# The D term of a state-space scan moved to TensorE, its bank emptied by ScalarE, its clip made by GpSimd

### Which function is being tuned?

```python
deltaA = exp(delta[..., None] * A)                        # 256 channels x 16 states
deltaB_u = clip(delta[..., None] * B * xc[..., None], -10, 10)
h = clip(a_t * h + bu_t, -20, 20)                         # over time, per channel and state
y = einsum('bldn,bln->bld', hs, C)                        # sum over the 16 states
y = clip(y + xc * D_param, -50, 50)
y = y * silu(z)
out = einsum('bld,ed->ble', y, W_out)
```

### What was edited?

D becomes a diagonal matrix for each half of the channels, made once by GpSimd. TensorE multiplies it with x (`xc`) into `y_ps` as the first product of a half, and the sums of states are added to it. ScalarE copies the full bank to `y_a` (`take_y`), and GpSimd clips it there and then gates it. For the last half of the last chunk VectorE clips straight out of the bank and gates, as before.

```diff
--- before.py
+++ after.py
@@ -184,7 +184,8 @@
         bmax = sb("bmax", [P, CHUNKS, TPC])
         diag = ring[:, 4, :].rearrange("p (i t) -> p i t", i=TPC)
         bnd_a, bnd_b, bnd_h = ring[:, 5:7, :], ring[:, 7:9, :], ring[:, 9:11, :]
-        y_a, y_b = probs[:, 0, 0:2, :], probs[:, 0, 2:4, :]
+        y_a, y_b = probs[:, 0, 0:2, :], probs[:, 0, 2, :]
+        d_diag = probs[:, 1, 0, 0:DI].rearrange("p (h e) -> p h e", h=HALVES)
         bnd_c = sb("bnd_c", [P, HALVES])
         bnd_m = sb("bnd_m", [P, CHUNKS])
         over = sb("over", [P, 1])
@@ -258,6 +259,7 @@
             sem(n) for n in ("delta_ps", "dxc_in", "decay_done", "bu_done", "h_done", "hc_done", "hc_used"))
         y_done, yout_ps, fin_ps, stored = (sem(n) for n in ("y_done", "yout_ps", "fin_ps", "stored"))
         clip_done, carry_set, carry_done, y_sum, y_clip = (sem(n) for n in ("clip_done", "carry_set", "carry_done", "y_sum", "y_clip"))
+        d_ready = sem("d_ready")
         eps_set = sem("eps_set")
         masked = sem("masked")
         w_stat, w_centred, x_centred = sem("w_stat"), sem("w_centred"), sem("x_centred")
@@ -545,10 +547,19 @@
                 pool.wait_ge(bu_done, q + 1)
                 nc.gpsimd.tensor_scalar(b, b, 10.0, -10.0, ALU.min, ALU.max).then_inc(clip_done, 1)
 
+            pool.wait_ge(weights_in, 16 * N_WEIGHTS)
+            pool.wait_ge(pj_ps, CHUNKS)
+            for hf in range(HALVES):
+                nc.gpsimd.tensor_scalar(d_diag[:, hf, :], ident[:, :], d_par[:, hf:hf + 1], None,
+                                        ALU.mult).then_inc(d_ready, 1)
+
             def gate_y(c, hf):
                 now = sz[:, hf, CW * c:CW * (c + 1)]
-                pool.wait_ge(y_clip, 2 * c + hf + 1)
-                nc.gpsimd.tensor_tensor(now, y_b[:, hf, :], now, ALU.mult).then_inc(y_done, 1)
+                n = 2 * c + hf + 1
+                pool.wait_ge(y_sum, n)
+                nc.gpsimd.tensor_scalar(y_a[:, hf, :], y_a[:, hf, :], 50.0, -50.0, ALU.min, ALU.max).then_inc(y_clip, 1)
+                pool.wait_ge(y_clip, n)
+                nc.gpsimd.tensor_tensor(now, y_a[:, hf, :], now, ALU.mult).then_inc(y_done, 1)
 
             def add_normed(c, n, done):
                 xs = x[:, TPC * c:TPC * (c + 1), :]
@@ -942,11 +953,15 @@
 
                 if q % (PAIRS // HALVES) == 0 and q:
                     pe.wait_ge(y_sum, q // (PAIRS // HALVES))
+                if q % (PAIRS // HALVES) == 0:
+                    c, hf, _, _ = group_of(2 * q)
+                    pe.wait_ge(d_ready, HALVES)
+                    mm(y_ps, d_diag[:, hf, :], xc[:, hf, CW * c:CW * (c + 1)], start=True, stop=True)
                 pe.wait_ge(hc_done, q + 2)
                 for m in range(2 * q, 2 * q + 4):
                     _, _, blk, sub = group_of(m)
                     mm(y_ps[32 * blk:32 * blk + 32, :], gather[:, sub, :], hc_ring[m // 2 % NHC][:, m % 2, :],
-                       start=(sub == 0), stop=(sub == SUBS - 1), tile_position=(0, 32 * blk),
+                       start=False, stop=(sub == SUBS - 1), tile_position=(0, 32 * blk),
                        skip_group_check=True).then_inc(hc_used, 1)
 
 
@@ -1287,11 +1302,21 @@
                 act.wait_ge(h_done, 2 * (q + 1))
                 f(carry[:, r:r + 2], h_ring[q % NH][:, :, CW - 1], ACT.Copy).then_inc(carry_done, 1)
 
+            def take_y(c, hf):
+                act.wait_ge(hc_used, GROUPS * c + GROUPS // HALVES * (hf + 1))
+                if c:
+                    act.wait_ge(y_done, 2 * c + hf - 1)
+                f(y_a[:, hf, :], y_ps, ACT.Copy).then_inc(y_sum, 1)
+
             decay(0)
             for q in range(Q):
                 c, i = divmod(q, PAIRS)
                 if q + 1 < Q:
                     decay(q + 1)
+                if c and i == Y_AT:
+                    take_y(c - 1, 1)
+                if i == Y_AT + PAIRS // HALVES:
+                    take_y(c, 0)
                 if c:
                     finish_on_act(c - 1, i)
                 if c < CHUNKS - 1:
@@ -1618,20 +1643,14 @@
             def start_of(m):
                 return carry[:, m % GROUPS:m % GROUPS + 1]
 
-            def finish_y(c, hf):
-
-                t = slice(CW * c, CW * (c + 1))
-                n = 2 * c + hf
-                dve.wait_ge(hc_used, GROUPS * c + GROUPS // HALVES * (hf + 1))
-                v.scalar_tensor_tensor(y_a[:, hf, :], xc[:, hf, t], d_par[:, hf:hf + 1], y_ps,
-                                       ALU.mult, ALU.add).then_inc(y_sum, 1)
-                dve.wait_ge(y_sum, n + 1)
-                v.tensor_scalar(y_b[:, hf, :], y_a[:, hf, :], 50.0, -50.0, ALU.min, ALU.max).then_inc(y_clip, 1)
+            def last_clip():
+                dve.wait_ge(hc_used, GROUPS * CHUNKS)
+                v.tensor_scalar(y_b, y_ps, 50.0, -50.0, ALU.min, ALU.max).then_inc(y_clip, 1)
 
             def last_gate():
                 now = sz[:, 1, CW * (CHUNKS - 1):]
                 dve.wait_ge(y_clip, 2 * CHUNKS)
-                v.tensor_tensor(now, y_b[:, 1, :], now, ALU.mult).then_inc(y_done, 1)
+                v.tensor_tensor(now, y_b, now, ALU.mult).then_inc(y_done, 1)
 
             def last_weigh():
                 q = Q - 1
@@ -1653,15 +1672,11 @@
                     c, i = divmod(q, PAIRS)
                     if 2 <= q + 1 < Q:
                         scan_input(q + 1)
-                    if c and i == Y_AT:
-                        finish_y(c - 1, 1)
-                    if i == Y_AT + PAIRS // HALVES:
-                        finish_y(c, 0)
                     for m in (2 * q, 2 * q + 1):
                         ready_for_scan(m)
                         scan(m)
                 last_weigh()
-                finish_y(CHUNKS - 1, 1)
+                last_clip()
                 last_gate()
                 dve.wait_ge(rstd_of[5], CHUNKS)
                 last_add(5, x3_done)
```

### Where does the old version spend its time?

How to read it: one execution, slowest core, us unless ns; L and a number is a source line. 1 busy time by engine, 2 the same in 40 slices (tenths; PEclk the granted TensorE clock), 3 DMA queues, 4 the chain that set the end, 5 groups by cost and what they waited for, 6 DMA issues and landing times.

```text
span 916.7 us, 15979 instructions
## 1 busy us (share of the span) xinstructions
PE 708.0 (77%) x5896; PEld 274.8 (30%) x5896; DVE 720.3 (79%) x1031; ACT 522.0 (57%) x1188; POOL 338.7 (37%) x333
## 2 busy tenths in 40 slices
PE   0677788898999998999999788885666666667654
PEld 0443333333332333223333445542111221211212
DVE  7578877898899798998960254667999999999981
ACT  1522546776878787888889444454333453643533
POOL 9200222111011003011010411001989988988981
PEclk9955979999999899999989998876677777777775
DMA  4162123200200000000000000000000000000000
GB/s 114 48 113 48 47 27 81 27 2 6 33 2 2 2 1 3 2 2 2 2 2 2 1 4 23 27 26 26 0 1 0 1 1 12 1 13 0 1 12 13
DMA packets 20884, 16.71 MB, mean 18 GB/s; under 512 B 3983, under 2 KB 19524, under 8 KB 20804
## 3 DMA queue, kind: packets, MB, share of 16 engines
q1 hardware_dynamic: 20804, 15.67, 7.9%
HBM read 11.01 MB, written 4.46 MB: 17 GB/s over the span
## 4 chain that ended last, share of the span: by engine, by line
PE 38%; DVE 36%; issue 9%; ACT 7%; POOL 6%; DMA 2%; SPq 1%; DVEq 0%; ACTq 0%
DVE maxcol L1437 21%; PE bank L764 9%; DVE arena_v L1673 7%; PE bank L746 5%; PE bank L727 4%; PE bank L863 3%; PE bank L907 3%; POOL arena_v L546 2%; DVE arena_v L1524 2%; POOL arena_v L565 2%; PE bank L842 2%; DVE xn L1330 2%; DMA split_parts<-parts 2%; ACT probs L1202 1%; PE bank L733 1%
## 5 line engine op out<-in xcount | busy, mean ns | idle before, releaser
L1437 DVE TENSOR_REDUCE maxcol<-bank 128x2 f32<-128x1024 f32 (+3 forms) x320 | 322.7, 1060 | 48.4 <-PE bank L733 28.7
L1202 ACT ACTIVATE probs<-bank 128x512 f32<-128x512 f32 (+3 forms) x640 | 300.4, 536 | 86.4 <-PE bank L746 80.0
L531 POOL TENSOR_SCALAR_AFFINE_SELECT probs<-probs 128x256 f32<-128x256 f32 x128 | 52.0, 406 | 416.1 <-ACT probs L1202 415.9
L764 PE MATMUL bank<-probs,arena_v 128*32 128x256 f32 (+3 forms) x2560 | 189.9, 376 | 0.5 <-POOL probs L531 0.5
L907 PE MATMUL bank<-arena_k,sel 32*128 32x512 f32 x512 | 104.1, 867 | 91.7 <-DVE arena_v L1524 87.7
L1673 DVE TENSOR_TENSOR_SCAN arena_v<-bank,carry,arena_v 128x512 f32<-128x512 f32 x128 | 156.8, 1266 | 5.9 <-POOL arena_v L546 5.1
L565 POOL TENSOR_TENSOR arena_v<-arena_v,c_rep 128x1024 f32<-128x1024 f32 x63 | 148.1, 2351 | 18.7 <-DVE arena_v L1673 15.0
L1280 ACT ACTIVATE bank<-bank,neg_ag 128x512 f32<-128x512 f32 x128 | 79.2, 657 | 129.4 <-PE bank L907 129.3
L746 PE MATMUL bank<-arena_q,arena_k 51*128 51x512 bf16 (+3 forms) x640 | 132.5, 368 | 7.1 <-ACT probs L1202 7.0
L727 PE MATMUL bank<-arena_k,arena_q 48*128 48x512 bf16 (+3 forms) x640 | 123.2, 369 | 18.6 <-DVE maxcol L1437 15.3
L546 POOL TENSOR_SCALAR arena_v<-arena_v 128x1024 f32<-128x1024 f32 x64 | 67.3, 1052 | 81.0 <-DVE arena_v L1524 75.7
(11 more groups left out here) (219 smaller groups left out, 699.1 us busy)
## 6 DMA issues: line engine op xcount, KB each, us to landing
split_parts<-parts SPq DMA_DIRECT2D x8, 384.0 KB, 3.6
arena_q<-split_parts SPq DMA_DIRECT2D x48, 64.0 KB
arena_k<-split_parts SPq DMA_DIRECT2D x48, 64.0 KB
x<-in_L_attn_x SPq DMA_DIRECT2D x4, 256.0 KB, 3.2
arena_q<-maxT SPq DMA_DIRECT2D x64, 3.0 KB
parts<-bc_rows SPq DMA_DIRECT2D x4, 256.0 KB
c_rep<-bc_rows SPq DMA_DIRECT2D x4, 256.0 KB
out_x<-x SPq DMA_DIRECT2D x4, 256.0 KB, 2.3
```

The costliest lines, as they stand in the source:

```text
L764: ins = mm(pv_ps[32 * n:32 * n + 32, lo:hi], vaug[:, j, 4 * quad + n, :], probs[:, s % 3, n, lo:hi], start=(j == 0 and part == 0), stop=(j ...
L1202: f(probs[:, s_ % 3, n, q0:CW], st_bank[(4 * s_ + n) % 3][:, q0:CW], ACT.Exp, scale=DK ** -0.5).then_inc(exp_done, 1)
L1437: v.tensor_reduce(maxcol[:, w_ % 2, i, 2 * m:2 * m + 2, g], job_banks("piece", gp)[:, :, 0:w], AX.X, ALU.max).then_inc(scores_max, 1)
```

### What were the times without the change?

| | |
|---|---|
| median of three runs | 915.85 us |
| the profiled execution | 918.38 us, span 916.7 us |
| VectorE busy | 720.3 us (79%) |
| TensorE busy | 708.0 us (77%) |
| ScalarE busy | 522.0 us (57%) |
| GpSimd busy | 338.7 us (37%) |
| one scan, 128x512, VectorE (L1673) | 1.266 us, x128 |
| one input product, 128x1024, VectorE (L1524) | 1.225 us, x64 |
| one weighing, 128x1024, GpSimd (L565) | 2.351 us, x63 |
| one clip of the input, 128x1024, GpSimd (L546) | 1.052 us, x64 |

### Did it help?

Run time went down by 0.58%.

The changed kernel took 912.5 us, the median of 12 runs, against 916.93 us for the kernel before on the same chips: ratio 0.9942, 95% interval 0.9914 to 0.9970, a gain of 4.4 us by the medians. The forecast was 910 us with a range of 905 to 914.

A forecast was written before the change was run, and what follows sets the result against it. The prediction took GpSimd's room in the scan stage as the bound: 11.4 us of waits less 5.3 us for seven added clips gives a 6 us gain, the tail's share inside it, hence 910 us, range 905 to 914.

The forecast's parts named there:

- GpSimd's room, not VectorE's relief, sets the gain: Scan stage: GpSimd's waits for scans, 11.4 us of real room, limit the gain, not the 11.8 us taken off VectorE.
- 3.76: Scan stage: VectorE's us per pair of groups, from two scans and one input product, 2 x 1.266 + 1.225.
- The clip on GpSimd costs 0.75 us, 5.3 us in all: Scan stage: seven added 128x512 clips on GpSimd, each estimated at 0.75 us including the wait between clip and gate.
- The stage gains 6 us: Scan stage: room of 11.4 us less 5.3 us for the clips, 6 us, the tail's share inside it.
- The tail's 0.9 us: Tail: one VectorE clip out of the bank stands for two steps, about 0.9 us more were VectorE alone the limit.
- the mean of 0.94 us: VectorE's clip of y in the kernel before, taken from the table as 0.94 us each time.
- TensorE's diagonal products and ScalarE's copies cost nothing: Scan stage: eight products stand ahead of TensorE's wait for weighed states, ScalarE is busy under 60%; nothing counted for either.
- The forecast's strongest case against itself: Scan stage: diagonal product delays spreading of delta, stalling the scan about 1.2 us per half chunk; time near 919 us.

### Why was the prediction right, and where it was not?

The main cause, outright: from the first gate of y in the scan stage on, a half chunk (8 pairs) lasts as long as GpSimd's own work for it plus what GpSimd waits for the one scan that VectorE's steps on y delay. Before, the work was 30.9 us and the wait 1.47 us; the change took VectorE's two steps away, the wait went, and the clip of y added 0.70 us of work, so that a half chunk fell from 32.4 to 31.6 us and the stage from 253.30 to 247.93 us. With the clip left off GpSimd in the changed kernel the stage fell by a further 4.27 us; with the clip on VectorE instead it fell by 2.9 us, although VectorE then did 4.8 us more.

- **GpSimd's room, not VectorE's relief, sets the gain.** Right. VectorE gave up 12.3 us of busy time in the stage, and the stage gained 5.4 us. Through the stage GpSimd's waits for the scans fell from 15.0 to 4.7 us, and seven clips with their steps added 4.9 us: 10.3 - 4.9 = 5.4 us. VectorE's pairs came 3.7 us apart where GpSimd waited for them, not 3.76, which the sum of three means had given; nothing else rested on that. The Trainium skill, Perfetto Trace Analysis, section Identifying the Most-Contended Engine, takes the engine with the highest occupancy as the one to work on, and adds in the next section that this can change over time. Over the whole span GpSimd is the least busy engine here, at 37%; in the stage alone it is busy 91%, and VectorE 97%. So the share in the stage names VectorE, and work taken off VectorE did gain; how much it gains, 5.4 us of 12.3, is read from GpSimd's waits and not from a share.
- **The clip on GpSimd costs 0.75 us, 5.3 us in all.** Right in kind, sized a little high: 0.62 us and a step of 0.08 us, 4.9 us.
- **The stage gains 6 us.** It gained 5.4 us. The sum was a room of 11.4 us less 5.3 us for the clips. The room was 10.3 us: it counted all 15 waits of its window, but only the seven of 1.55 us, 1.47 us over the usual step, went, and the waits of about 0.2 us in the first pairs, where VectorE sets the pace, stayed. So the room was sized 1.1 us too high, the clips 0.4 us, and the two errors partly cancel. The medians gained 4.4 us, with an interval of 2.8 to 7.9 us, so the 1 us between stage and medians says nothing.
- **The tail's 0.9 us.** Wrong. The forecast counted on this from one clip in place of two steps. VectorE's part of the tail shrank from 1.94 to 1.41 us, since the clip from SBUF there had cost only 0.43 us and not the mean of 0.94 us that the forecast took, and the end of the tail did not move: TensorE's last eight products took 1.16 us before and 1.9 us after, at a lower granted clock (0.60 after, 1.00 before).
- **TensorE's diagonal products and ScalarE's copies cost nothing.** Right. Without the products the stage was 247.64 us, 0.3 us shorter. VectorE's waits for TensorE's spreading rose from 0.3 to 2.1 us in the stage, but from the first gate on GpSimd, which sets the pace, never waited, for the products or for the copies. The forecast's strongest case against itself, a stall of 1.2 us in each half chunk by these products, did not come.
- **What the forecast left out.** It spoke of room as if GpSimd's waits went with any work taken off VectorE. The wait belongs to one place. With the clip alone moved, and D times x and the sum left on VectorE ahead of the scans, the stage was 252.34 us, a gain of 1.0 us only, as GpSimd still waited 0.6 to 0.9 us behind that step. With that one instruction moved behind the two scans of its pair, and nothing else, it was 247.76 us. So TensorE's product and ScalarE's copy bring their 4.4 us by clearing the place ahead of the scan, 0.75 us of work and in most halves 0.51 us of waiting for TensorE's sum, and a move within VectorE's own order brings as much. One thing stays open: VectorE's clip out of the bank, 0.68 us, stood ahead of the same scan, and GpSimd waited behind it no more than 0.22 us from the second gate on, where it waited 0.6 to 0.9 us behind the product and sum. VectorE never waited for TensorE's sum ahead of that clip; but in two of the seven half chunks it did not wait ahead of the product and sum either, and GpSimd waited all the same. The move helps only with the clip off VectorE: with the whole y step of the kernel before, clip included, behind the scans, the stage was 257.36 us, 4 us longer, as the clip took 2.0 to 2.6 us beside GpSimd's weighing and VectorE became the slower engine.

The direction and the range held; the whole-time gain is measured with an interval of 0.3% to 0.9%, and the forecast of 0.6% lies in it.

### What carries over to other kernels?

Where two engines hand each other buffers with two slots each, add up the work of both for one round of the loop, and then look at which wait comes back at the same place in every round: the round lasts as long as the slower engine's work plus that wait. An extra step on the other engine costs by where it stands, so try it behind the work that the pacing engine is waiting for before moving it to a third engine, and read from the trace how long it lasts in its new place: the same move made one kernel here 4.6 us shorter in its stage and another 4 us longer. Compare such kernels by the length of the stage, when the code ahead of it varies by more than the effect.

### What did the runs show of the hardware?

**VectorE's clip from SBUF waits for GpSimd's instruction.** In the kernel before the same 128x512 clip took 0.43 to 1.49 us. The timelines of GpSimd and VectorE, 704 to 742 us, in order of time:

```profile
706.13 2.35 POOL L565 TENSOR_TENSOR arena_v<-arena_v,c_rep 128x1024 f32<-128x1024 f32 x1
707.91 0.85 DVE L1629 TENSOR_SCALAR probs<-probs 128x512 f32<-128x512 f32 x1
708.69 2.45 DVE L1673 TENSOR_TENSOR_SCAN arena_v<-bank,carry,arena_v 128x512 f32<-128x512 f32 x2
...
738.55 2.35 POOL L565 TENSOR_TENSOR arena_v<-arena_v,c_rep 128x1024 f32<-128x1024 f32 x1
739.71 1.47 DVE L1629 TENSOR_SCALAR probs<-probs 128x512 f32<-128x512 f32 x1
```

The clip ends at 708.76 and 741.18 us, each time 0.28 us after GpSimd's weighing (708.48 and 740.90 us), whenever it began. All seven clips of the stage end 0.28 or 0.29 us after a weighing, and so do the seven of the kernel with the whole y step behind the scans (0.27 to 0.28 us). This is also why GpSimd's wait in the kernel before is the same each time, 1.55 or 1.56 us: the next two scans, 2.45 us, start when the clip ends, and so always at the same distance behind GpSimd's weighing. How long the clip took, 0.69 to 1.49 us, made no difference to it. Read out of the bank, the same clip took 0.68 us in the stage, seven times out of seven, and 0.69 us in the tail. The Trainium skill, SBUF — State Buffer, section Who interferes with whom, says that a `tensor_scalar` on VectorE can enter a two-port mode, when its operands meet the conditions for it, and then shares a port pair with GpSimd, which the first to issue holds for its whole instruction. The ends of these clips agree, 14 of 14. The pair of instructions was not tested apart from the kernel.

**TensorE's last products ran at either clock level, and eight of them took 1.16 to 2.1 us.** Stretches of the tail, before and then after (columns: stretch and length us, busy us of PE, PEld, DVE, ACT, POOL, granted clock, DMA share, GB/s):

```profile
895.60:897.30 1.70, 1.68 (x12) 1.48 (x8) 1.44 (x3) 0.00 (x0) 0.00 (x0) 0.66 0.00 0
897.30:897.78 0.48, 0.00 (x0) 0.00 (x0) 0.43 (x1) 0.00 (x0) 0.00 (x0) 1.00 0.00 0
897.78:898.98 1.20, 1.16 (x8) 0.97 (x8) 0.00 (x0) 0.00 (x0) 0.00 (x0) 1.00 0.00 0
```

```profile
889.55:891.20 1.65, 1.65 (x11) 1.65 (x8) 1.38 (x2) 0.00 (x0) 0.00 (x0) 0.50 0.00 0
891.20:893.15 1.95, 1.91 (x10) 1.72 (x9) 0.00 (x0) 0.00 (x1) 0.00 (x0) 0.60 0.00 0
```

Before, TensorE stood still for half a microsecond until the gate was done, and then did the eight products of the second half at clock 1.00, the level of 2.4 GHz. After, VectorE was done in time, the products ran on without a pause, and they had a mean clock of 0.60, mostly at the lower level of 1.2 GHz. The other three kernels with the shorter step of VectorE in the tail had no pause either: sixteen products in 3.3 to 3.8 us. Of the three others with the longer step one paused for 0.17 us and did its last eight products in 1.16 us at 1.00; the other two had no pause and took 3.89 and 4.21 us for the sixteen. In the two kernels with a pause the mean clock was above 0.50 already in the first eight products (0.66 and 0.54), so the pause may as well follow from the clock, TensorE being done before the gate, as the clock from the pause. Which it is, and why the clock rose later elsewhere, was not tried.
